# Reordering the second attention: both tiles' first scores before the last queries, contexts before the last transposes, folds between softmax steps

**Profile.** One profiled execution on the slowest core, in us unless ns is written; L12 is line 12 of the kernel. 1 busy time (PEld: TensorE's weight loads), 2 busy tenths in 40 slices (PEclk: granted clock), 3 DMA queues, 4 the chain that ended last, 5 costly groups with the idle time before them and its releaser, 6 DMA issues.

```text
span 127.3 us, 2303 instructions; the slowest of 8 cores (126.6 to 127.3 us)
## 1 busy us (share of the span) xinstructions
PE 117.3 (92%) x860; PEld 97.5 (77%) x862; DVE 90.6 (71%) x226; ACT 63.9 (50%) x122; POOL 43.8 (34%) x49
## 2 busy tenths in 40 slices
PE   5948999999989999999999999989997999999970
PEld 2236686978669999999999999869893559749960
DVE  0669479325878443996989768975589989875861
ACT  4065446262466626737563524463479685424820
POOL 5638300007070899964499500000038200000010
PEclk9995589999999999999999999999999999999997
DMA  4999999999999958096298960000000000000002
GB/s 98 206 310 303 313 323 345 322 329 330 326 326 331 340 190 238 17 228 162 86 198 180 302 230 0 0 3 5 0 0 0 5 0 0 0 0 0 0 5 82
DMA packets 4906, 19.54 MB, mean 153 GB/s; under 512 B 544, under 2 KB 1184, under 8 KB 4256
## 3 DMA queue, kind: packets, MB, share of 16 engines
q1 hardware_dynamic: 4896, 19.40, 50.4%
HBM read 19.13 MB, written 0.26 MB: 152 GB/s over the span
## 4 chain that ended last, share of the span: by engine, by line
PE 72%; DVE 14%; DMA 5%; issue 3%; POOL 2%; ACT 1%; SPq 1%
PE bank L1154 18%; PE bank L1165 10%; DMA early_inputs<-in_early 5%; PE bank L1191 5%; PE bank L1265 5%; PE bank L1219 5%; PE bank L1100 4%; PE bank L1077 4%; PE bank L1212 3%; PE bank L1019 3%; PE bank L1271 2%; PE bank L1001 2%; PE bank L1033 2%; PE bank L1010 2%; DVE prob_sum L698 1%
## 5 line engine op out<-in xcount | busy, mean ns | idle before, releaser
L427 POOL TENSOR_TENSOR expert_lo<-expert_raw,expert_hi 128x512 fp32r<-128x512 f32 x16 | 22.3, 1423 | 27.8 <-ACT expert_hi L828 20.0
L1165 PE MATMUL bank<-expert_raw,layer_weights 128*128 128x256 f32 x64 | 15.1, 382 | 0.0
L1154 PE MATMUL bank<-yT_hi,expert_hi 128*128 128x256 f32 x64 | 14.1, 302 | 0.0
L1154 PE MATMUL bank<-yT_hi,expert_lo 128*128 128x256 f32 x64 | 12.8, 281 | 0.0
L1154 PE MATMUL bank<-yT_lo,expert_hi 128*128 128x256 f32 x64 | 12.7, 280 | 0.0
L1165 PEld LDWEIGHTS bank<-expert_raw,layer_weights 128*128 128x128 f32 x64 | 11.6, 190 | 1.3
L1100 PE MATMUL bank<-zeros_bf 128*128 128x512 bf16 x33 | 11.1, 500 | 1.4 <-POOL zeros_bf L396 1.3
L828 ACT ACTIVATE expert_hi<-expert_raw 128x1024 fp32r<-128x1024 f32 x8 | 8.5, 1058 | 6.5 <-DMA expert_raw<-in_experts 6.5
L1154 PEld LDWEIGHTS bank<-yT_hi,expert_hi 128*128 128x128 f32 x64 | 10.2, 189 | 0.3
L641 DVE TENSOR_TENSOR layer_weights<-q_cos_sin,bank 128x256 f32<-128x256 f32 x16 | 6.5, 413 | 4.9 <-ACT q_cos_sin L868 4.9
L868 ACT ACTIVATE q_cos_sin<-bank 128x256 f32<-128x256 f32 x16 | 5.9, 379 | 8.2 <-PE bank L1154 8.2
(11 more groups left out here) (165 smaller groups left out, 267.5 us busy)
## 6 DMA issues: line engine op xcount, KB each, us to landing
expert_raw<-in_experts SPq DMA_DIRECT2D x8, 512.0 KB, 11.9
layer_weights<-in_layer SPq DMA_DIRECT2D x2, 1536.0 KB, 14.6
layer_weights<-in_layer SPq DMA_DIRECT2D x1, 2560.0 KB, 13.6
ffn_raw<-in_ffn SPq DMA_DIRECT2D x3, 768.0 KB, 20.6
layer_weights<-in_layer SPq DMA_DIRECT2D x2, 1024.0 KB, 19.2
expert_raw<-in_experts SPq DMA_DIRECT2D x8, 256.0 KB, 9.5
next_inputs<-in_next SPq DMA_DIRECT2D x1, 528.0 KB, 13.2
kv_in<-in_kv SPq DMA_DIRECT2D x1, 512.0 KB, 24.2
```

Of the source, the lines that this page charges most:

```text
L427: G.tensor_tensor(wlo[:, e % RING, cols], raw[:, e % RING, cols], whi[:, e % RING, cols].bitcast(FP32), ALU.subtract).then_inc(s_wl, 1)
L1154: last = mm(dst, ww[:, c, o:o + P], yy[:, c], start=(j + c == 0), stop=(j == 2 and c == CT - 1))
L1165: last = mm(ps_d[e][t], act_[:, e % 2, f, t * P:(t + 1) * P], w[:, f], start=(f == 0), stop=(f == 1))
```

**Old kernel.**

- time, median of 3 runs: 129.88 us (129.66 to 140.36)
- the profiled execution: 129.57 us, span 127.3 us
- busy share of the span: PE 92%, VectorE (DVE) 71%, ScalarE (ACT) 50%, GpSimd (POOL) 34%
- chain that ended last: PE 72%, DVE 14%, DMA 5%, issue 3%, POOL 2%, ACT 1%
- GpSimd subtraction of a maximum (L333), mean: 1042 ns
- second attention in the timeline: first queries 84.68 us, projection (L1219) from 104.30 us by the chain of waits, 5.75 us long

**Reference program.**

```python
def _L1_xattn_ref(hidden_q, kv_c, Wq, w_kc_q, w_kc_kv, W_qr, W_kr, Wo):
    q_hk = (hidden_q @ Wq.T).reshape(b, s, H, K)
    q_big = jnp.einsum('bshk,hkq->bshq', q_hk, w_kc_q)
    kv_rope = kv_c * cos[None] + _rotate_half(kv_c) * sin[None]
    q_r = jnp.einsum('bshq,hqr->bhsr', q_big, W_qr)
    k_r = jnp.einsum('bld,hdr->bhlr', kv_rope, W_kr)
    scores = jnp.einsum('bhsr,bhlr->bhsl', q_r, k_r)
    attn = jax.nn.softmax(scores, axis=-1)
    ctx_c = jnp.einsum('bhsl,bld->bhsd', attn, kv_rope)
    ctx_lat = jnp.einsum('bhsd,hkd->bshk', ctx_c, w_kc_kv)
    return ctx_lat.reshape(b, s, H * K) @ Wo.T
...
x = x + jnp.tanh(g_xattn[0]) * _L0_xattn_ref(...)
x = x + jnp.tanh(g_ffn[0]) * _L0_ffn_ref(...)
x = x + jnp.tanh(g_xattn[1]) * _L1_xattn_ref(_layernorm(x, axis=-1), ctx_512, ...)
x = x + jnp.tanh(g_ffn[1]) * _L1_ffn_ref(_layernorm(x, axis=-1), ...)
```

**Patch.** Only the order of instructions changes; what is computed stays. TensorE makes both tiles' first scores after five of the eight query products. VectorE takes the second tile's first sum before the first tile's second maximum, does folds 8 and 9 between softmax steps, and the last step of fp8 piece 6 after the contexts. GpSimd normalises the second tile's first half before it subtracts for the second half. ScalarE's program is reordered to fit. The first tile's context products stand before the second tile's last transposes, and the counts waited for on the copied transposes follow the new order.

```diff
 # GpSimd
             shift1(G, pool, 1, 0)
             normalise(G, pool, 0, 0)
+            normalise(G, pool, 1, 0)
             shift1(G, pool, 1, 1)
-            normalise(G, pool, 1, 0)
...
 # VectorE
             excess(6)
             rounded(6)
-            fp8(6)
...
             maximum1(0, 0)
             shift1(V, dve, 0, 0)
             maximum1(1, 0)
             sums1((0, 0))
+            sums1((1, 0))
+            fold(8)
             maximum1(0, 1)
             shift1(V, dve, 0, 1)
             maximum1(1, 1)
-            sums1((1, 0), (0, 1))
+            sums1((0, 1))
             normalise(V, dve, 0, 1)
+            fold(9)
             sums1((1, 1))
             normalise(V, dve, 1, 1)
-            for i in range(8, 12):
-                fold(i)
+            fold(10)
+            fold(11)
             context_low(0)
             context_low(1)
+            fp8(6)
             for n in (7, 8):
                 excess(n)
                 rounded(n)
...
 # ScalarE
             def probsT_(t, j):
-                act.wait_ge(s_pT1, 2 * t + j + 1)
+                act.wait_ge(s_pT1, NT * j + t + 1)
...
-            overflow(6)
-            queries(3)
-            spread_(7)
             act.wait_ge(s_r3, 1)
             exps1(0, 0)
             copy_scores(0)
+            queries(3)
+            exps1(1, 0)
+            overflow(6)
+            fold(9)
+            spread_(7)
             copy_scores(1)
-            exps1(1, 0)
             exps1(0, 1)
-            fold(9)
+            probsT_(0, 0)
             fold(10)
             exps1(1, 1)
-            probsT_(0, 0)
+            probsT_(1, 0)
             fold(11)
             probsT_(0, 1)
-            probsT_(1, 0)
             probsT_(1, 1)
...
 # TensorE
-            def queries(i):
+            def queries(i, pairs=range(2)):
...
             def context(t, b):
-                pe.wait_ge(s_pTs1, 2 * (t + 1))
+                pe.wait_ge(s_pTs1, NT + t + 1)
...
             queries(0)
             queries(1)
-            queries(2)
+            queries(2, range(1))
             pe.wait_ge(s_mix, NT * NE)
             pe.wait_ge(s_kv, 2)
             scores1(0, 0)
+            scores1(1, 0)
+            queries(2, range(1, 2))
             queries(3)
-            scores1(1, 0)
+            fold_out(9)
             scores1(0, 1)
             scores1(1, 1)
-            fold_out(9)
+            probsT_1(0, 0)
             fold_out(10)
-            probsT_1(0, 0)
+            probsT_1(1, 0)
             fold_out(11)
             pe.wait_ge(s_kv, 4)
             probsT_1(0, 1)
-            probsT_1(1, 0)
             context(0, 0)
+            context(0, 1)
             probsT_1(1, 1)
-            context(0, 1)
             context(1, 0)
             context(1, 1)
```

More of the change, by code:

```diff
@@ L1182, in _ @@
             fold_out(8)
-            def queries(i):
+            def queries(i, pairs=range(2)):
                 pe.wait_ge(s_fd, 4 if i >= 2 else 2)
-                for q in (2 * i, 2 * i + 1):
+                for q in (2 * i + n for n in pairs):
                     for j, (w, yy) in enumerate(split_passes((mhi, mlo), (yhi, ylo))):
@@ L1192, in queries @@
                                       start=(j + c == 0), stop=(j == 2 and c == CT - 1))
-                last.then_inc(s_qt, 1)
+                if q % 2:
+                    last.then_inc(s_qt, 1)
             def scores1(t, j):
```

**Predicted.** Bound by a ladder of softmax steps that VectorE mostly paces. Projection about 3.65 us late, last residual 0.8 us more: 129.9 + 3.65 + 0.8 = 134.3 us; predicted 134.2 us, range 131.5 to 137.5.

**Outcome.** Run time went up by 3.5%.

The changed kernel takes 134.37 us (median of 4 runs, 133.99 to 134.51) against 129.77 us before: 1.0353 times as long, 95% interval 1.0323 to 1.0382. It is slower by about 4.6 us. The run of the kernel before that took 140.36 us, and one of a later kernel at 142.10 us, fell into a slower state of the chip and stand outside the ratios. The profiled execution took 134.42 us, with a span of 132.2 us on its slowest core.

The account below looks back on a forecast made before the run.

Parts of the forecast that it names:

- The softmax steps up to the first tile's second half: VectorE: first maximum 1.5 us earlier, next half's near 96.75 instead of 94.49, second half normalised near 100.65: 2.05 us lost.
- The evictions on ScalarE: Behind the first tile's second normalising, ScalarE has two evictions ahead of the one the first context needs: about 0.6 us.
- The order of contexts and transposes: PE does both first-tile context products before the second tile's last transposes, whose eviction no longer hides: 1.0 us lost.
- The additional fp8 step behind the contexts: After the projection's start VectorE has one more fp8 step, holding the last residual up by some 0.8 us.
- The granted clock: Slow side, outside the sum: PE's new idle stretches may cost granted clock during the projection, some 3 us more.
- The way to a gain: Exponentials soon enough that VectorE doesn't stall at the second tile's sum; 1.5 us carry through: 128.4 us; over 2% faster: 0.05.

Follow-up runs that it names:

- a later kernel: Changed kernel with VectorE's fold 8, next half's maximum and subtraction ahead of the second tile's first sum, and contexts in the old order: 131.85 us, 1.0135 of before.

**Why the prediction was right in the total, and where its terms missed.**

The prediction was 134.2 us and slower; 134.37 us was measured, against 129.77 before. The direction and the times of the softmax steps were right, but two terms were too dear, the granted clock was left out of the sum, and the misses nearly cancelled.

- **The main cause.** The kernel is slower mainly because its first context products start later and then run at a lower clock. To the end of the last VectorE step, counted from the first query product, 4.63 us were lost. The first context product came 1.89 us later (17.20 instead of 15.31 us). Then the granted clock fell to 0.53 in the first context products, behind a stretch in which TensorE mostly stood idle, and cost 1.70 us; the new order of contexts and transposes cost 0.87 us, and the end 0.17 us. Runs show the clock's part and the order's: with zeros multiplied in the idle stretch the kernel took 132.86 us, with the old order of contexts and transposes 133.51. Of the 1.89 us they place only a part: with VectorE's next maximum and fold 8 ahead of the second tile's first sum, the first context came 0.47 us earlier, the clock no longer fell, and the kernel took 132.44 us; with the old order of contexts on top 131.85.
- **The softmax steps up to the first tile's second half** were to lose 2.05 us: an earlier first maximum on VectorE, then a stall at the second tile's first sum, then fold 8, and only then the next half's maximum. These times came out. VectorE stood 1.52 us at that sum. Measured from the first query, the first maximum started 1.31 us earlier (1.5 predicted), the next half's maximum 2.08 us later (2.26), and the normalising ended 1.81 us later (15.66 against 13.85 us). That VectorE mostly paces these steps did not come out: with fold 8 and that maximum ahead of the sum, the maximum came 1.72 us earlier, the normalising ended 0.64 us earlier, and the first context started 0.47 us earlier.
- **The evictions on ScalarE** ahead of the one that the first context needs were to cost 0.6 us more. From the end of the normalising to the first context it took 1.54 us instead of 1.46, 0.08 more: ScalarE began the needed eviction at 101.73 us, 0.12 us after the transposes ended.
- **The order of contexts and transposes** was put at 1.0 us and measured 0.87 at full clock; undoing it alone gave 0.86 us of the time back.
- **The additional fp8 step behind the contexts** was to hold the last residual up by 0.8 us. This step failed. The residual came 0.18 us later after the projection's start (5.96 instead of 5.78 us), and the last VectorE step 0.17 us later. The prediction's own rows gave less than 0.8: such a step takes 0.69 us, and VectorE had 0.32 us to spare there.
- **The granted clock** stood outside the sum, as a risk of some 3 us in the projection. In the profiled execution it fell on six of eight cores, in the context products and not in the projection (clock 1.00 there), and cost 1.70 us. Since the slowest core makes the time, six cores are as good as all. This step was mis-sized and misplaced: a risk that should have been a term.
- **The sum.** Predicted 2.05 + 0.6 + 1.0 + 0.8 = 4.45 us; measured 1.81 + 0.08 + 0.87 + 1.70 + 0.17 = 4.63. That the totals agree is luck: the four predicted terms were 1.52 us too dear together, and the clock's 1.70 us were not counted.
- **The way to a gain**, that the exponentials come soon enough for VectorE not to stall, failed at ScalarE: it waited 3.06 us for the third queries, which TensorE made behind the second tile's scores, and took its first exponential only then, at 92.40 us, although VectorE's subtraction ended at 91.55.
- **What stays open.** With VectorE's and the contexts' order mended, 1.44 us remain ahead of the first context, without a single cause shown. The next half's scores end 10.1 us after the first query instead of 8.95, but the maximum behind them starts only 0.36 us later than before the change. Behind it, TensorE waits 1.00 us for GpSimd's normalising of the second tile's first half; the change puts this ahead of GpSimd's second subtraction, and its transposes ahead of the first tile's second ones. Neither of these two moves was undone, so this rival is untested. Taking away two of three passes of the query products in front of the scores won 0.49 us, moving ScalarE's copy of the scores, exponential and one eviction forward 0.28; the two weren't tried together, and scores and queries weren't put back in their old order, as this pulls ScalarE's and VectorE's orders with it.

**What to carry to other kernels.**

A step that fills a hole must be ready before the hole and stand in front of the wait: fold 8 was ready (put in front of the sum, it ran 2.45 us earlier after the first query), but stood behind the sum for which VectorE waited 1.52 us, so that its 0.64 us came on top of the wait. When a reorder opens an idle stretch on TensorE, put the granted clock into the sum as a term, by the matmuls that follow the stretch: here 1.98 us became 3.68. And measure a gain where the chain ends: 1.72 us won at one engine's step became 0.47 us at the first context. When two groups of an in-order engine's matmuls surround a transposition whose eviction someone waits for, leave one of them behind the transposition, to cover the eviction: here that was worth 0.87 us.

**What the runs showed of the hardware that was not expected.**

- The clock fell after the same waits on some cores and not on others: in one execution core 1 and core 6 both waited 1.6 and 0.8 us, and the context products took 3.68 and 1.98 us; with the old order of contexts and transposes it fell on four of eight cores. With the stretch filled by matmuls on zeros it fell on none. The Trainium skill, "TensorE: Matmul & The Clock Gate", section "What's actually happening", says that "the default state is throttled, and activity releases the throttle"; the trace agrees as far as the filled stretch shows it.
- A normalising on VectorE beside a GpSimd operation takes longer: 0.69 us in the changed kernel, 1.24 in the kernel with VectorE's and the contexts' order mended and ScalarE's score copy and exponential moved forward, where it starts while GpSimd subtracts (timeline of core 1):

```profile
97.48 1.04 POOL L333 TENSOR_TENSOR probs<-probs,score_max 128x512 f32<-128x512 f32 x1
...
97.83 1.24 DVE L339 TENSOR_TENSOR probs<-probs,sum_recip 128x512 f32<-128x512 f32 x1
```

  It ends at 99.07 us, 0.55 us after GpSimd's end. The Trainium skill, "SBUF — State Buffer", section "Who interferes with whom", says that a VectorE instruction with two SBUF inputs contends with a GpSimd instruction that reads SBUF and that the later one waits for the earlier. By that, as an estimate, it would have ended at 98.52 + 0.69 = 99.21 us; it ended 0.14 us before that, so the trace agrees to 0.14 us.
